# Value products of a gated cross-attention block: three passes over split values of two batches instead of full-precision products per batch

### What is the reference?

```python
x = x + tanh(g_xattn[0]) * xattn(layernorm(x), ctx, Wq, bq, Wkv, bkv, Wo, bo)
x = x + tanh(g_ffn[0]) * ffn(layernorm(x), w12, b12, w3, b3)
# xattn: q = query @ Wq + bq;  k, v = split(kv @ Wkv + bkv)
#        softmax(q k^T / sqrt(128)) v, then @ Wo + bo
# ffn:   x1, x2 = split(x @ w12^T + b12);  (silu(x1) * x2) @ w3^T + b3
```

### What was edited?

- A value turn is no longer one batch with two heads in two 64-column products, but one head `u` with two batches (`pair`) in one 128-column product of three passes. Values and wo are split into high and low parts (ScalarE makes the high, VectorE the low part). For u = 1 the two batches stand in swapped order, so batches 1 and 3 have the heads of a pair swapped; their m and score bias are loaded back in the same order.
- Value copies are all on ScalarE, except that VectorE takes pair 1 where a part holds nothing but value turns; key copies are all on VectorE (but for the first sum). A pair-0 turn is copied in two halves of 64 partitions.
- In a part, value turns now come ahead of key turns; the first 16 value turns move into the phase ahead of step 0, and the token tiles of batch 0 move into the first four heads there.
- One ring of seven 2 KB stages replaces three for m and five for v; a key store is now one turn (192 KB). Loading m back is done in pieces of 512 bytes, in eight transfers for odd batches.
- `probs` has two slots instead of three. The b3 row of the last batch is added by VectorE in blocks 2 and 3 of the feed-forward part, no longer by GpSimd.

```diff
-WEAVE = ((4, 8, 4, 8), (4, 8, 4, 8), (6, 4, 6, 4), (4, 4, 0, 4),
+WEAVE = ((4, 4, 4, 4), (4, 4, 4, 4), (6, 4, 6, 4), (4, 4, 0, 4),
          (6, 4, 4, 4), (6, 4, 4, 4), (4, 4, 4, 4), (4, 4, 0, 4),
          (6, 4, 6, 4), (6, 4, 6, 4), (4, 8, 4, 8), (0, 8, 0, 8))
+FIRST_VALUES = 16
...
 def value_turns(sg):
-    return [("V", sg, k, half, b) for k in range(KC) for half in range(2) for b in range(BATCH)]
+    return [("V", sg, k, half, u, pair) for k in range(KC) for half in range(2) for u in range(2)
+            for pair in range(PAIRS)]
...
-            parts[n, part] = with_bias(keys[:m]) + values[:v]
+            parts[n, part] = values[:v] + with_bias(keys[:m])
...
-FIRST_KEYS = with_bias(key_turns(0))
+FIRST = with_bias(key_turns(0))
+for _n in range(FIRST_VALUES // 4):
+    _after = FIRST.index(("M", 0, SH - FIRST_VALUES // 4 + _n, MC // 2 - 1)) + 1
+    FIRST[_after:_after] = value_turns(0)[4 * _n:4 * _n + 4]
...
+BY_DVE = {turn for part in WOVEN.values() if all(other[0] == "V" for other in part)
+          for turn in part if turn[5] == 1}
...
             def value_product(turn):
-                _, sg, k, half, b = turn
-                unit, g = wo_unit(sg, k, half), value_group(sg, k)
-                if b == 0:
-                    pe.wait_ge(values_in[g % 2], 16 * (g // 2 + 1))
-                    pe.wait_ge(wo_in[unit % W_RING], 16 * (unit // W_RING + 1))
+                _, sg, k, half, u, pair = turn
+                unit, g = wo_unit(sg, k, half, u), value_group(sg, k)
+                pe.wait_ge(ctx_ready, CTX_PARTS + g + 1)
+                pe.wait_ge(wkv_ready, KVJ + unit)
                 free_bank(turn)
-                for u in range(2):
-                    mm = pe.matmul(on(turn)[u * KEYS:(u + 1) * KEYS, :], values_sb[:, g % 2, b * KEYS:(b + 1) * KEYS],
-                                   wo_ring[:, unit % W_RING, u, :], start=True, stop=True)
-                mm.then_inc(w_ready, 1)
+                both = slice(u, u + 2)
+                three_pass(on(turn)[:, :],
+                           values_hi[:, g % 2, pair, both, :].rearrange("p u m -> p (u m)"),
+                           values_lo[:, g % 2, pair, both, :].rearrange("p u m -> p (u m)"),
+                           wo_hi[unit % WO_RING][:, :], wo_lo[unit % WO_RING][:, :], True, True).then_inc(w_ready, 1)
...
             def value_product_out(turn):
-                _, sg, k, half, b = turn
-                wait_made(act, turn)
-                if b == 0:
-                    act.wait_ge(v_ready, sg * 4)
-                    to = v_raw[:, k, half * HALF:(half + 1) * HALF]
+                _, sg, k, half, u, pair = turn
+                ps = on(turn)
+                wait_made(act, turn)
+                stage = v_stage[free_stage(act, turn)]
+                if pair == 0:
+                    own, other = slice(u * KEYS, (u + 1) * KEYS), slice((1 - u) * KEYS, (2 - u) * KEYS)
+                    if sg >= 1:
+                        act.wait_ge(v_ready, sg * 4)
+                    nc.scalar.activation(v_raw[own, k, half * HALF:(half + 1) * HALF], ps[own, :], ACT.Copy)
+                    nc.scalar.activation(stage[other, :], ps[other, :], ACT.Copy).then_inc(act_turn, 1)
                 else:
-                    n = v_store(sg, k, half, b)
-                    free_v_stage(act, n)
-                    to = v_stage[n % V_SLOTS][:, :]
-                nc.scalar.activation(to, on(turn)[:, :], ACT.Copy).then_inc(act_turn, 1)
+                    nc.scalar.activation(stage[:, :], ps[:, :], ACT.Copy).then_inc(act_turn, 1)
+
+            def split_wo_hi(unit):
+                act.wait_ge(wo_in[unit % WO_RING], 32 + 16 * (unit // WO_RING + 1))
+                if unit >= WO_RING:
...
+                    wait_made(act, ("V", sg, k, half, u, PAIRS - 1))
+                nc.scalar.activation(wo_hi[unit % WO_RING][:, :], wo_raw[unit % WO_RING][:, :], ACT.Copy)\
+                    .then_inc(wkv_hi_ready, 1)
...
                 products_out(WOVEN.get((n, 0), ()))
 
                 ahead = t == T - 1 and i + 1 < NI
+                for unit in wo_units(WOVEN.get((n, 1), ())):
+                    split_wo_hi(unit)
                 if ahead:
                     split_m_hi(i + 1, 0)
                     split_m_hi(i + 1, 1)
...
             def key_product_out(turn):
                 _, sg, h, c2 = turn
...
                 wait_made(dve, turn)
                 dve.wait_ge(m_ready, (sg - 1) * MP)
                 nc.vector.tensor_copy(m_raw[:, h, 2 * c2:2 * c2 + 2, :], ps[:, :, 0, :])
-                free_m_stage(dve, n)
-                nc.vector.tensor_copy(m_stage[n % M_SLOTS][:, :, c:c + 2, :].rearrange("p b c m -> p c b m"),
+                nc.vector.tensor_copy(m_stage[free_stage(dve, turn)][:, :, :, :].rearrange("p b c m -> p c b m"),
                                       ps[:, :, 1:BATCH, :]).then_inc(dve_turn, 1)
...
+            def split_wo_lo(unit):
+                s = unit % WO_RING
+                dve.wait_ge(wkv_hi_ready, KVJ + unit)
+                nc.vector.tensor_tensor(wo_lo[s][:, :], wo_raw[s][:, :], wo_hi[s][:, :].bitcast(F32), ALU.subtract)\
+                    .then_inc(wkv_ready, 1)
...
+                if b % 2 == 0:
+                    sp.dma_start(to, source).then_inc(m_in, 128)
+                else:
+                    for u in range(2):
+                        for k in range(MC // 2):
+                            sp.dma_start(to[:, u::2, k, :], source[:, 1 - u::2, k, :]).then_inc(m_in, 16)
...
+            def add_b3(t):
+
+                b = BATCH - 1
+                dve.wait_ge(norm_ready, norm_turn(ln2(b), t) + 1)
+                if t == 0:
+                    dve.wait_ge(b3_added, b * T)
+                nc.vector.tensor_tensor(acc[b % 2][:, t, :], acc[b % 2][:, t, :], b3_row[:, :], ALU.add)\
+                    .then_inc(b3_added, 1)
```

More of the change, by code:

```diff
@@ L58 @@
 WARM_UPS = 24
-W_RING = 2
-V_SLOTS = 5
-M_SLOTS = 3
+WQ_RING = 3
+WO_RING = 4
+SLOTS = 7
 M0_SLOTS = 5
@@ L140, in woven_parts @@
     keys = [turn for sg in range(1, SG) for turn in key_turns(sg)]
-    values = [turn for sg in range(SG) for turn in value_turns(sg)]
+    values = [turn for sg in range(SG) for turn in value_turns(sg)][FIRST_VALUES:]
     parts = {}
@@ L178, in bank_turns @@
     n = 0
-    for turn in FIRST_KEYS:
+    for turn in FIRST:
         put(turn, n % 5)
         n += 1
-        if turn[0] == "M" and turn[2] % 2 == 1 and turn[3] == MC // 2 - 1:
-            for tokens in token_turns("L1", 0, turn[2] // 2):
+        if turn[0] == "M" and turn[2] < T and turn[3] == MC // 2 - 1:
+            for tokens in token_turns("L1", 0, turn[2]):
                 put(tokens, n % 5)
@@ L204, with stage_places, store_of, wo_units @@
 AT = {turn: n for n, turn in enumerate(TURNS)}
[L205 to L210, removed]
 def by_act(turn):
-    if turn in WOVEN_AT:
-        return WOVEN_AT[turn] % 2 == 0
-    return turn[0] in ("K", "M", "L1", "L2")
+    if turn[0] == "V":
+        return turn not in BY_DVE
+    return turn[0] in ("K", "L1", "L2") or (turn[0] == "M" and turn[1] == 0)
 def by_dve(turn):
-    if turn in WOVEN_AT:
-        return WOVEN_AT[turn] % 2 == 1
+    if turn[0] == "V":
+        return turn in BY_DVE
     return turn[0] in ("C", "M", "L1", "A")
+BY_DVE = {turn for part in WOVEN.values() if all(other[0] == "V" for other in part)
+          for turn in part if turn[5] == 1}
+def stage_places():
+    numbers = {}
+    for turn in FIRST + [turn for n in range(len(WEAVE)) for part in range(2) for turn in WOVEN[n, part]]:
+        if turn[0] == "V" or (turn[0] == "M" and turn[1] >= 1):
+            numbers.setdefault(store_of(turn), len(numbers))
+    return numbers
+def store_of(turn):
+    return turn[:4] if turn[0] == "V" and turn[5] == 0 else turn
+STORE_AT = stage_places()
+def wo_units(turns):
+    out = []
+    for turn in turns:
+        if turn[0] == "V" and turn[5] == 0:
+            out.append(((turn[1] * KC + turn[2]) * 2 + turn[3]) * 2 + turn[4])
+    return out
 ACT_TURN, DVE_TURN = {}, {}
@@ L333, in build @@
         row_sum = small("row_sum", [P, 2, SH])
+        t1_start = top[0]
         t1_sb = small("t1_sb", [P, HC, P])
+        wo_hi = [at(f"wo_hi{s}", [P, HALF], F32R, place)
+                 for s, place in enumerate((158 * KB, 166 * KB, 180 * KB, t1_start))]
         ps_w = [bank("ps_w0"), bank("ps_w1")]
@@ L373, in build @@
         wq0_in = [sem(f"wq0_in{h}") for h in range(SH)]
-        wq_in = [sem(f"wq_in{s}") for s in range(W_RING)]
-        wo_in = [sem(f"wo_in{s}") for s in range(W_RING)]
+        wq_in = [sem(f"wq_in{s}") for s in range(WQ_RING)]
+        wo_in = wkv_in[1:1 + WO_RING]
         sb_stored = sem("sb_stored")
@@ L378, in build @@
         m0_stored = [sem(f"m0_stored{s}") for s in range(M0_SLOTS)]
-        m_stored = [sem(f"m_stored{s}") for s in range(M_SLOTS)]
-        v_stored = [sem(f"v_stored{s}") for s in range(V_SLOTS)]
```

(222 more changed lines are left out.)

173 lines of the change are left out of this document (84 added, 89 removed).

### What does the profiler show before the change?

One profiled execution on the slowest core, in us unless ns is written; L12 is line 12 of the kernel. 1 busy time (PEld: TensorE's weight loads), 2 busy tenths in 40 slices (PEclk: granted clock), 3 DMA queues, 4 the chain that ended last, 5 costly groups with the idle time before them and its releaser, 6 DMA issues. The chain is left out here.

```text
span 1521.1 us, 18964 instructions
## 1 busy us (share of the span) xinstructions
PE 1505.0 (99%) x7072; PEld 1191.6 (78%) x7072; DVE 1039.5 (68%) x1555; ACT 596.8 (39%) x934; POOL 320.5 (21%) x336
## 2 busy tenths in 40 slices
PE   9999999999999999999999999999999999999999
PEld 9965667666578888888888888888777788888887
DVE  5554555545578866887678877777876776677664
ACT  5643233323334433344333443334533643363221
POOL 1333222222222232022320233200142024200000
PEclk9999999999999999999999999999999999999999
DMA  9768666666643445134451244414355535475443
GB/s 365 278 213 303 202 203 214 211 211 213 220 180 118 159 154 193 60 114 159 164 182 64 110 160 159 132 56 193 111 159 178 208 133 194 140 286 184 166 167 111
DMA packets 102378, 267.19 MB, mean 176 GB/s; under 512 B 11792, under 2 KB 30352, under 8 KB 98448
## 3 DMA queue, kind: packets, MB, share of 16 engines
q1 hardware_dynamic: 57072, 169.50, 32.6%
q0 software_dynamic: 23424, 79.71, 14.8%
q10 hardware_dynamic: 21792, 16.78, 3.4%
HBM read 169.44 MB, written 96.50 MB: 175 GB/s over the span
## 5 line engine op out<-in xcount | busy, mean ns | idle before, releaser
L898 PE MATMUL ps_o<-v_hi,pt_hi 128*128 128x512 f32 x512 | 205.6, 401 | 1.2 <-DVE v_stage L1484 1.2
L898 PE MATMUL ps_s<-m_hi,x_hi 128*128 128x512 f32 x512 | 200.7, 392 | 0.4 <-DVE m_lo L1459 0.4
L900 PE MATMUL ps_o<-v_hi,pt_lo 128*128 128x512 f32 x512 | 200.2, 391 | 0.0
L900 PE MATMUL ps_s<-m_hi,x_lo 128*128 128x512 f32 x512 | 199.6, 390 | 0.0
L899 PE MATMUL ps_o<-v_lo,pt_hi 128*128 128x512 f32 x512 | 199.5, 390 | 0.0
L899 PE MATMUL ps_s<-m_lo,x_hi 128*128 128x512 f32 x512 | 199.3, 389 | 0.0
L1519 DVE TENSOR_TENSOR probs<-ps_s,sbias 128x512 f32<-128x512 f32 x64 | 44.2, 690 | 129.8 <-PE ps_s L900 92.1
L1201 ACT ACTIVATE pt_hi<-ps_t 128x512 fp32r<-128x512 f32 x64 | 38.2, 597 | 239.6 <-PE ps_t L999 239.6
L1583 DVE TENSOR_TENSOR l_lo<-l_raw,l_hi 128x512 fp32r<-128x512 f32 x168 | 131.4, 828 | 1.0 <-ACT l_hi L1210 1.0
L1552 DVE SCALAR_TENSOR_TENSOR acc<-ps_o,tanh_g,acc 128x512 f32<-128x512 f32 x128 | 93.2, 746 | 41.4 <-PE ps_o L900 41.4
L898 PEld LDWEIGHTS ps_s<-m_hi,x_hi 128*128 128x128 f32 x512 | 96.1, 188 | 29.9 <-issue 9.7
(11 more groups left out here) (184 smaller groups left out, 2945.7 us busy)
## 6 DMA issues: line engine op xcount, KB each, us to landing
v_scratch<-v_stage POOLq DMA_DIRECT2D x96, 256.0 KB, 5.8
m_raw<-m_scratch SPq DMA_DIRECT2D x12, 2048.0 KB, 8.6
v_raw<-v_scratch SPq DMA_DIRECT2D x12, 2048.0 KB, 9.6
m_scratch<-m_stage POOLq DMA_DIRECT2D x48, 384.0 KB, 5.6
r_raw<-r_scratch SPq DMA_DIRECT2D x18, 1024.0 KB, 8.8
wo_ring<-wo SPq DMA_DIRECT2D x32, 512.0 KB, 6.5
l_raw<-w SPq DMA_DIRECT2D x64, 256.0 KB, 3.7
wq_ring<-wq_t SPq DMA_DIRECT2D x24, 512.0 KB, 4.4
```

The lines of the kernel that those rows point to most:

```text
L898: pe.matmul(ps, w_hi_ap, m_hi_ap, start=first, stop=False, skip_group_check=resumed)
L900: return pe.matmul(ps, w_lo_ap, m_hi_ap, start=False, stop=final, skip_group_check=resumed)
```

### How long did it take before?

| | before |
|---|---|
| time, median of 3 runs | 1523.86 us (1522.81 to 1525.82) |
| the profiled execution | 1522.93 us, span 1521.1 us |
| TensorE busy | 1505.0 us, 99% |
| VectorE busy | 1039.5 us, 68% |
| ScalarE busy | 596.8 us, 39% |
| GpSimd busy | 320.5 us, 21% |
| granted TensorE clock | 1.0 over the whole span |
| TensorE, value products (L953) | 512 records, 126.0 us busy |
| TensorE, key products (L941) | 512 records, 125.2 us busy |
| stores of v_stage | 96, 256 KB each, 5.8 us to land |
| stores of m_stage | 48, 384 KB each, 5.6 us to land |

### What was predicted before the run?

TensorE was taken to bound the kernel, busy 1505 of 1521 us. 1523.9 - 27.5 (value products) + 4 (first phase, late bank releases) = 1500 us, 1.6% faster, range 1494 to 1510.

### Faster or slower?

Run time went down by 0.56%.

The changed kernel took 1515.29 us (median, 1514.22 to 1518.02), the kernel before 1523.83 us in the same runs: ratio 0.9944, 95% interval 0.9932 to 0.9956. It is faster, by 8.5 us, where 24 us were forecast, and lies above the range of 1494 to 1510 us.

A forecast was written before the change was run, and what follows sets the result against it.

The forecast's parts named there:

- TensorE's saving: Value products: four turns fall from 3.58 to 2.72 us, 0.86 us less, 32 times: 27.5 us off the path.
- The charge of 4 us for the first phase and for late bank releases: Added to the forecast time for the tight phase with 16 value turns and for banks released late: 4 us.
- 44 us of ScalarE's work against 42 us of TensorE's: First phase, where 16 value turns, four token tiles and eight wo splits meet: the only place called tight.
- With keys behind them [...], five banks absorb this: Woven parts: four value turns want about 3.6 us of ScalarE against TensorE's 2.7; keys on VectorE and five banks cover it.
- ScalarE's copies: Value copies, nearly all on ScalarE: pair 0 needs two half-height copies at 0.60 us each.
- VectorE's mean load: Woven stretch: VectorE, busy 22.79 of 40 us, was said to have room for some 44 us of wo splitting.
- b3 on VectorE: The b3 additions, about 1.4 us each on VectorE, were said to have slack.
- The reload of m in pieces of 512 bytes: The smaller pieces in reloading m and v were said to have slack; no time charged.
- The strongest way to the other side: In-order ScalarE falls behind; 24 woven parts each make TensorE wait over 1.2 us, 30 us in all, about 1526 us; slower 0.04.

### Why was the prediction right about TensorE's saving and wrong about the waits?

The main cause of the measured outcome: TensorE's own work for the value products fell by 27.5 us, and 21 us of that were given back, 18.2 us as new waits of TensorE for VectorE and ScalarE and 2.7 us as half clock behind the longest of them. Of the 22.4 us of waits after the change, 10.0 us are for a PSUM bank that VectorE emptied late (three waits at its accumulate, which adds the attend product to the output), 9.1 us end behind VectorE's split of a wo unit that the value product needs (seven waits), and 3.3 us are others. The longest, 6.94 us in step 11 with the slow turns behind it, cost 9.6 us. With two reorderings on VectorE and ScalarE, no other change, the kernel took 1504.68 us instead of 1515.29. So the runs show half of the 21 us; the other half is read from the trace.

- **TensorE's saving: right.** The forecast had a value turn fall from 0.895 to 0.68 us, 128 times, 27.5 us. The trace after shows 0.68 us. The Trainium skill, FP8 and Floating Point Precision, "TensorE Precision Notes", states that true float32 is four passes through the array; three passes then take three quarters, and the trace agrees (0.68 / 0.895 = 0.76).
- **The charge of 4 us for the first phase and for late bank releases ("I charge 4 us for that and for late bank releases"): wrong, and the step that failed.** It measured 21.0 us. The first phase, ahead of step 0, alone took 4.0 us (waits of 0.79, 1.80 and 1.80 us, against 0.38 before), all of the charge. It was not tight for the reason given, 44 us of ScalarE's work against 42 us of TensorE's: ScalarE was busy there for 37.5 of 48.5 us and TensorE for 44.1, and the two long waits end behind VectorE's splits of wo. The twelve woven steps took another 14.3 us (18.1 us of waits against 3.8), and the clock 2.7. The sum is -27.5 + 4.0 + 14.3 + 2.7 - 2.2 (feed-forward) + 0.6 (start) = -8.1 us, against 8.4 us of the span.
- **"With keys behind them [...], five banks absorb this" (value turns ahead of key turns leave ScalarE time for its copies): right where there are keys, and blind where there are none.** Putting keys ahead of values again took the kernel to 1533.02 us, so value turns first do shield TensorE from ScalarE's copies. But the second parts of steps 3, 7 and 11 hold value turns only, and the waits of 1.54, 1.55 and 6.94 us stand exactly there.
- **The late engine was looked for in the wrong place.** The forecast weighed ScalarE's copies. The bank that was late was one that VectorE had to empty of the attend product. VectorE's mean load had room (22.79 of 40 us before, 28.39 after), but the accumulate stood last in a queue of fixed order, behind splits of wo that themselves waited up to 2.78 us for a load. With the accumulate moved ahead in those three steps the kernel took 1507.86 us; with the last two wo splits moved behind it in steps 10 and 11, 1508.84 us.
- **The clock was left out.** In the changed kernel the granted clock fell to its lower level, 1.2 GHz, in the wait of 6.94 us, and the five value turns behind it took 6.13 us instead of 3.4. Filling that wait with 30 useless products kept the clock at 1.00 (3.54 us for the five turns) and took the kernel to 1512.5 us. The Trainium skill, TensorE: Matmul & The Clock Gate, "HAM oscillation — how this bites in real kernels", describes a wait within a loop that throttles the clock for the work that follows; the trace agrees (0.50 from 408 to past 414 us).
- **b3 on VectorE: slack, as forecast.** No loss. With it back on GpSimd the kernel took 1515.09 us, and only the traces show 1.6 us in the feed-forward part. That this is a contention of GpSimd and VectorE was not tried by itself.
- **The reload of m in pieces of 512 bytes: harmless, as forecast.** Steps 12 to 63, where it happens, took 623.5 us against 623.6. No run changed it alone, nor the third slot of `probs` that was given up.

The strongest way to the other side was named as ScalarE and late splits making TensorE wait over 1.2 us in each of 24 parts, 30 us. The kind was right, the spread was not: TensorE waited 22.4 us from 56 to 430 us, 10.0 us of that in three places and 9.1 us in seven.

Not settled: the seven waits of 9.1 us, 1.80 us (twice) in the first phase and 1.49, 1.06, 0.58, 0.55 and 1.87 us in steps 0, 1, 2, 6 and 10. In the trace each ends just behind VectorE's start on a split of wo, which stands behind its work on keys or its split of v; no run moved those splits alone.

### What carries over to other kernels?

When a change makes the bounding engine faster, go through the stretches where it now has the least work between two waits, not the mean load of the helpers: for each, find the last instruction that frees its bank, and add up what stands ahead of it in that engine's queue, loads that those instructions wait for included. Put what frees a bank of the bounding engine ahead of preparation that is needed later, and split a batch of preparation so that its last pieces, whose loads are youngest, do not hold up the rest. Count a wait of a few microseconds on TensorE with the slow clock behind it.

### What did the runs show of the hardware that was not expected?

- A short wait can be enough for the clock. With the last two wo splits of steps 10 and 11 put behind the accumulate TensorE idled for 2.18 and 0.28 us with little work around them, and the clock was 0.50 from 408 to 410 us; with the accumulate of steps 3, 7 and 11 moved ahead as well, a wait of 2.72 us was followed by 0.50 from 406 to 408 us. Other waits of that size left it at 1.00: 3.03 us before 165.59 us and 3.44 us before 308.98 us with key turns put ahead of value turns again, while one of 3.40 us before 202.59 us brought 0.50. From one wait alone it could not be told here.
- Two float32 products of 64 columns of the array and 512 moving columns each cost 0.895 us together before, hardly more than two of 128 and 256, a key turn, at 0.86 us. So they ran side by side in the array. The Trainium skill, TensorE: Matmul & The Clock Gate, "Part 3: Packing small matmuls — row/col tiling", states that products in different tiles of the array run at once; the trace agrees.
- VectorE's splits of the left side in the feed-forward part took 989 ns on average from 1060 to 1200 us with GpSimd adding b3, 982 ns with b3 put back there, and 866 ns with VectorE adding it itself.
